# Two-layer conditioned cross-attention on eight cores: row-wise transfers, 128-wide score weights, and normalisation moved behind the projections

**Profile.** How to read it: one execution, slowest core, us unless ns; L and a number is a source line. 1 busy time by engine, 2 the same in 40 slices (tenths; PEclk the granted TensorE clock), 3 DMA queues, 4 the chain that set the end, 5 groups by cost and what they waited for, 6 DMA issues and landing times.

```text
span 178.8 us, 2661 instructions; the slowest of 8 cores (171.4 to 178.8 us)
## 1 busy us (share of the span) xinstructions
PE 112.1 (63%) x1046; PEld 82.7 (46%) x1046; DVE 66.6 (37%) x207; ACT 58.0 (32%) x122; POOL 25.8 (14%) x33
## 2 busy tenths in 40 slices
PE   2400800999999998703609405980039979999983
PEld 2200600568898867402405305750036647667752
DVE  2600530167545059401705403590012775770001
ACT  3100300252022186910503103450013635667750
POOL 8700000029001504040240200010000000000000
PEclk9999975599955599985895855798556999999995
DMA  3899993320000004331342222241111110000000
GB/s 82 195 213 275 148 145 93 128 98 20 0 0 0 0 4 120 102 115 75 112 137 100 80 67 96 71 115 81 81 56 57 54 41 0 4 0 10 0 4 6
DMA packets 3940, 13.34 MB, mean 75 GB/s; under 512 B 666, under 2 KB 2458, under 8 KB 3577
## 3 DMA queue, kind: packets, MB, share of 16 engines
q1 hardware_dynamic: 3929, 13.19, 27.7%
HBM read 10.73 MB, written 2.36 MB: 73 GB/s over the span
## 4 chain that ended last, share of the span: by engine, by line
PE 55%; issue 21%; DMA 16%; DVE 4%; ACT 1%; SPq 1%; DVEq 0%
DMA ctxn<-ctx 16%; PE bank L598 9%; PE bank L652 8%; PE bank L630 7%; PE bank L533 3%; PE bank L525 3%; PE bank L609 2%; PE bank L395 2%; PE bank L425 2%; PE bank L498 2%; PE bank L680 2%; PE bank L547 2%; PE bank L466 2%; PE bank L445 1%; PE bank L440 1%
## 5 line engine op out<-in xcount | busy, mean ns | idle before, releaser
L1090 DVE TENSOR_REDUCE mx<-bank 112x1 f32<-112x500 f32 x48 | 31.3, 674 | 50.9 <-PE bank L598 50.6
L598 PE MATMUL bank<-kst,qblk 128*112 128x500 bf16 x48 | 20.6, 469 | 37.1 <-issue 37.0
L598 PEld LDWEIGHTS bank<-kst,qblk 128*112 128x112 bf16 x48 | 6.5, 148 | 44.0 <-issue 42.8
L630 PEld LDWEIGHTS bank<-qblk,kst 128*125 128x125 bf16 x192 | 19.1, 149 | 6.3 <-issue 4.0
L856 ACT ACTIVATE pd<-bank 125x448 f32<-125x448 f32 x20 | 10.9, 544 | 32.9 <-PE bank L630 32.6
L630 PE MATMUL bank<-qblk,kst 128*125 128x112 bf16 x192 | 20.7, 234 | 0.0
L395 PE MATMUL bank<-pa,ctxn 125*128 125x125 f32 x24 | 5.5, 384 | 21.3 <-DMA ctxn<-ctx 21.3
L395 PEld LDWEIGHTS bank<-pa,ctxn 125*128 125x128 f32 x24 | 4.3, 208 | 23.8 <-DMA ctxn<-ctx 22.2
L721 ACT ACTIVATE ctxT<-bank 128x500 f32<-128x500 f32 x6 | 3.5, 588 | 26.3 <-PE bank L395 26.3
L856 ACT ACTIVATE P0T<-bank 125x448 f32<-125x448 f32 x15 | 8.2, 544 | 6.1 <-PE bank L630 5.9
L652 PE MATMUL bank<-pd,v 125*32 125x112 f32 x160 | 9.7, 281 | 0.0
(11 more groups left out here) (202 smaller groups left out, 204.4 us busy)
## 6 DMA issues: line engine op xcount, KB each, us to landing
kst<-k_scr SPq DMA_DIRECT2D x3, 562.5 KB
ctxn<-ctx SPq DMA_DIRECT2D x2, 750.0 KB
kst<-ones SPq DMA_DIRECT2D x2, 750.0 KB, 23.4
k_scr<-kpc SPq DMA_DIRECT2D x6, 250.0 KB
kst<-k_scr SPq DMA_DIRECT2D x3, 375.0 KB
pd<-D SPq DMA_DIRECT2D x1, 963.0 KB, 31.0
kst<-k_scr SPq DMA_DIRECT2D x5, 187.5 KB
k_scr<-kpc SPq DMA_DIRECT2D x6, 125.0 KB
```

What stands on the lines that cost most here:

```text
L598: mm(bank[maxima_bank(n)][0:W2, 0:CH], qblk[:, b, w, :], kst[b][:, w, c * CH:(c + 1) * CH], start=True, stop=True).then_inc(sem("a_full"), 1)
L630: last = mm(scB[n % 2][0:KP, j * W2:(j + 1) * W2], kst[b][:, w, t * KP:(t + 1) * KP], qblk[:, b, w, :], start=True, stop=True)
L1090: v.tensor_reduce(mx[:, n // NC, n % NC:n % NC + 1], bank[maxima_bank(n)][0:W2, 0:CH], AX.X, ALU.max).then_inc(sem("a_free"), 1)
```

**Starting point.**

| what | value |
| --- | --- |
| measured time, median of 2 runs | 182.7 us (182.02 to 183.38) |
| the profiled execution: its own time / span of its slowest core | 180.54 us / 178.8 us |
| busy of the span: PE / DVE / ACT / POOL | 112.1 / 66.6 / 58.0 / 25.8 us |
| chain that ended last | PE 55%, issue 21%, DMA 16%, DVE 4% |
| DMA over the span | 13.34 MB, mean 75 GB/s |
| granted TensorE clock, cores | 0.806 to 0.870 |
| `maxima` reduction on VectorE (L1090) | 48 of 674 ns |
| exponential on ScalarE (L856) | 20 of 544 ns, 15 of 544 ns, 9 of 545 ns in its three largest groups |
| four context transposes in the chain at 57.16 us (L395) | 0.83 us |
| eight value matmuls in the chain at 170.67 us (L652) | 0.33 us |
| sixteen value matmuls in the chain at 119.44 us (L652) | 0.52 us |
| transfer of the ones, two of 750 KB | issued at 10.74 us, 23.4 us to landing (median) |

**Computes.**

```python
# x (16,56,128); cond (16,128); ctx (16,1500,128); H = 128
# layer 0: attention of x over the raw context, then a small mixture of experts
nx = layer_norm(x, ln_gamma, ln_beta)
w0 = softmax((nx @ Wq0) @ (ctx @ Wk0).T * H**-0.5)
evidence = w0 @ (ctx @ Wv0)
combined = concat(nx, evidence, cond)            # 384 wide
router = softmax(combined @ router_W + router_b)  # 3 experts
h = silu(combined @ e_w1 + e_b1)                  # 3 x 256
routed = sum_e((h @ e_w2 + e_b2) * router)
g = sigmoid(silu(combined @ gate_w1 + gate_b1) @ gate_w2 + gate_b2)
x1 = x + g * (routed @ out_w + out_b)
# layer 1: 16 heads of 8, over the normalised and modulated context
def ada_ln(y, c, W, b):                           # h: y without its mean, over its deviation
    scale, bias = split(silu(c) @ W + b)
    return (1 + scale) * (y - mean(y)) / sqrt(var(y) + eps) + bias
q = ada_ln(x1, cond, Wss_q, bss_q) @ Wq + bq
k, v = split(ada_ln(ctx, cond, Wss_kv, bss_kv) @ Wkv + bkv)
out = softmax(q_h @ k_h.T / sqrt(8)) @ v_h        # for each of 16 heads
return x1 + out @ Wp + bp
```

**Patch.** Five things change together. (1) Contexts are loaded in three column chunks each, rows 0 to 111 and 112 to 124 apart, and the small R weights ahead of them; D is loaded in two parts. A fetch of keys becomes one transfer per slot, each of 16 rows, into every sixth partition of `kst`; only two rows of ones are loaded. (2) `qblk` and `kst` shrink to 98 partitions; each set of query weights is padded to 128 columns and each set of key weights overlaps the next tile, 128 columns wide. (3) From group 1 on, value matmuls of two units run together. (4) The scaled contexts and their second transposes are gone: the raw transposed contexts are projected (weights are still centred), keys are multiplied by the inverse deviation when they leave PSUM, values in ScalarE's copy. For the keys the deviations go to DRAM and come back broadcast to 128 partitions (`rB`). (5) Idle matmuls (bf16, 512 columns) are put between the early steps: 7, 1, 4, 1, 1, 1, 1 of them, where there were 1 and 1. Smaller edits: the maxima are spread by bf16 matmuls, the softmax sums are summed and spread by one matmul in place of two steps, and the selection tile is filled by ScalarE.

```diff
-STEPS += [(n,) for n in range(HALVED * KT, UNITS)]
+STEPS += [(n, n + 1) for n in range(HALVED * KT, UNITS, 2)]
...
-        hn = [sb("hn0", [KP, KT, H]), P0T]
-        hT = [sb("hT0", [128, S]), P0]
-        kr = ctxT
+        rB = [sb(f"rB{b}", [128, S]) for b in range(B)]
+        kr = [sb("kr0", [128, S]), P0]
-        kst = [sb(f"kst{b}", [128, NW, S], BF16) for b in range(B)]
+        kst = [sb(f"kst{b}", [KR, NW, SW], BF16) for b in range(B)]
-        qblk = sb("qblk", [128, B, NW, W2], BF16)
+        qblk = sb("qblk", [KR, B, NW, KW], BF16)      # KR = 98, KW = 128
...
-            def load_context(b):
-                load(f"ctx{b}", ctxn[b][:, :, :], a["ctx"][b].rearrange("(p t) d -> p t d", t=KT))
+            def load_context(b, c):
+                tiles = slice(TPC * c, TPC * c + TPC)
+                for lo, hi in KP_PARTS:                 # (0, 112), (112, 125)
+                    load(f"ctx{b}_{c}", ctxn[b][lo:hi, tiles, :], a["ctx"][b].rearrange("(p t) d -> p t d", t=KT)[lo:hi, tiles, :])
...
-                sp.dma_start(kst[b][SLOTS:128, :, :].rearrange("r w s -> r (w s)").bitcast(I32), a["ones"]).then_inc(sem("ones_loaded"), 16)
+                sp.dma_start(kst[b][MROWS, :, 0:S].bitcast(I32), a["ones"][0:KR - SLOTS, :].rearrange("r (w s) -> r w s", w=NW)).then_inc(sem("ones_loaded"), 16)
...
-                sp.dma_start(kst[b][16 * slots[0]:16 * (slots[0] + n), lo:hi, :].rearrange("p w s -> p (w s)"),
-                             k_scr[b][part][:, lo:hi, :].rearrange("r w s -> r (w s)").unsqueeze(0).broadcast_to((n, 16, (hi - lo) * S))
-                             ).then_inc(sem(f"k_loaded{b}_{lo}"), 16)
+                for slot in slots:
+                    sp.dma_start(kst[b][slot:SLOTS:len(K_PART), lo:hi, 0:S],
+                                 k_scr[b][part].rearrange("(w r) s -> r w s", w=NW)[:, lo:hi, :]).then_inc(sem(f"k_loaded{b}_{lo}"), 16)
...
+                g.dma_start(r_scr[b], rstd[b][:, :]).then_inc(sem(f"r_stored{b}"), 16)
+                pool.wait_ge(sem(f"r_stored{b}"), 16)
+                g.dma_start(rB[b][:, :], r_scr[b].rearrange("p t -> (p t)").unsqueeze(0).broadcast_to((128, S))).then_inc(sem(f"rB_loaded{b}"), 16)
...
+            def idle(n):
+                for _ in range(n):
+                    mm(bank[7][:, 0:512], warm[:, 0:128], warm[:, :], start=True, stop=True)
...
-                fill(u, mm(turn_bank(u)[:, 0:CH], wsc[:, b, 0:H], hT[b][:, c * CH:(c + 1) * CH], start=True, stop=True))
+                fill(u, mm(turn_bank(u)[:, 0:CH], wsc[:, b, 0:H], ctxT[b][:, c * CH:(c + 1) * CH], start=True, stop=True))
...
-                mm(bank[maxima_bank(n)][0:W2, 0:CH], qblk[:, b, w, :], kst[b][:, w, c * CH:(c + 1) * CH],
+                mm(bank[maxima_bank(n)][:, 0:CH], qblk[:, b, w, :], kst[b][:, w, c * CH:(c + 1) * CH],
                    start=True, stop=True).then_inc(sem("a_full"), 1)
...
-                    last = mm(scB[n % 2][0:KP, j * W2:(j + 1) * W2], kst[b][:, w, t * KP:(t + 1) * KP], qblk[:, b, w, :],
+                    last = mm(scB[n % 2][:, j * W2:(j + 1) * W2], kst[b][:, w, t * KP:t * KP + KW], qblk[:, b, w, 0:W2],
                               start=True, stop=True)
...
+            def scale_keys(b, c):
+                u, at = f"k{b}_{c}", slice(c * CH, (c + 1) * CH)
+                dve.wait_ge(*full(u))
+                dve.wait_ge(sem(f"rB_loaded{b}"), 16)
+                v.tensor_tensor(kr[b][:, at].rearrange("k (t p) -> k t p", p=KP), turn_bank(u)[:, 0:CH].rearrange("k (t p) -> k t p", p=KP),
+                                rB[b][:, :].rearrange("k (p t) -> k t p", t=KT)[:, TPC * c:TPC * c + TPC, :],
+                                ALU.mult).then_inc(turn_free[turn(u)[0]], 1)
```

More of the change, by code:

```diff
@@ L41 @@
 MROWS = slice(SLOTS, SLOTS + 2)
+KR = SLOTS + 2
+KW, SW = 128, KP * (KT - 1) + 129
+KP_PARTS = (0, 112), (112, KP)
 VW = 32
@@ L63 @@
 MAXIMA_6 = 2 * MAXIMA_5
-COPY_AT = 1
+COPY_AT = 2
 TAIL = 12
@@ L92 @@
                 + [(KT * g + KT + after, stage, name, g) for g in range(GROUPS)
-                   for after, stage, name in ((4, 2, "sum"), (7, 3, "rs"), (10, 5, "y"))])
+                   for after, stage, name in ((5, 2, "sum"), (9, 5, "y"))])
 TURNS = (["Wqk", "bT"] + [f"cT{b}_{c}" for b in range(B) for c in range(NC)]
-         + ["ss", "wc0", "hT0_0", "hT0_1", "hT0_2"]
-         + ["k0_1", "wc1"] + [f"hT1_{c}" for c in range(NC)] + ["k1_0", "k1_1", "v0_2", "k1_2", "m0"]
+         + ["ss", "wc0", "wc1", "k0_1", "k1_0", "k1_1", "v0_2", "k1_2", "m0"]
          + ["yc" if name == "yc" else f"{name}{k}" for _, _, name, k in BESIDE])
@@ L149, in program @@
         rows = sb("rows", [3 * NF, R_W])
-        ctxn = [sb(f"ctxn{b}", [KP, KT, H]) for b in range(B)]
+        ctxn = [sb(f"ctxn{b}", [128, KT, H]) for b in range(B)]
         xT, center, ident, condT = (pa[:, A_AT[n]] for n in ("xT", "center", "ident", "condT"))
@@ L247, in load, with load_sources @@
                 sp.dma_start(dst, src).then_inc(sem(f"loaded_{name}"), 16)
-            def load_context(b):
-                load(f"ctx{b}", ctxn[b][:, :, :], a["ctx"][b].rearrange("(p t) d -> p t d", t=KT))
+            def load_context(b, c):
+                tiles = slice(TPC * c, TPC * c + TPC)
+                for lo, hi in KP_PARTS:
+                    load(f"ctx{b}_{c}", ctxn[b][lo:hi, tiles, :], a["ctx"][b].rearrange("(p t) d -> p t d", t=KT)[lo:hi, tiles, :])
+            def load_sources(part):
+                lo, hi = D_PARTS[part]
+                load(f"D{part}", pd[:, lo:hi], a["D"][:, lo:hi])
             load("A", pa[:, :], a["A"])
             load("B", pb[:, :], a["B"])
[L254 to L257, removed]
+            load("R", rows[:, :], a["R"])
             for b in range(B):
-                sp.dma_start(kst[b][SLOTS:128, :, :].rearrange("r w s -> r (w s)").bitcast(I32), a["ones"]).then_inc(sem("ones_loaded"), 16)
+                for c in range(NC):
+                    load_context(b, c)
+            load_sources(0)
+            load("C", pc[:, :], a["C"])
+            load("F", pf[:, :], a["F"])
+            load_sources(1)
+            load("E", pe_[:, :], a["E"])
+            for b in range(B):
+                sp.dma_start(kst[b][MROWS, :, 0:S].bitcast(I32), a["ones"][0:KR - SLOTS, :].rearrange("r (w s) -> r w s", w=NW)).then_inc(sem("ones_loaded"), 16)
+            load("G", pg[:, :], a["G"])
             def store(b, part, lo, hi):
@@ L312, in _ @@
             pool.wait_ge(sem("q0T_clear"), 1)
-            g.memset(qblk[96:128, :, :, :], 0.0).then_inc(sem("qblk_clear"), 1)
-            pool.wait_ge(sem("qblk_clear"), 1)
-            g.memset(sel[:, :, :, :], 0.0).then_inc(sem("sel_clear"), 1)
[L316 to L326, removed]
+            for h in range(2):
+                g.memset(mask[h][0:SLOTS, :], float(h)).then_inc(sem("mask_filled"), 1)
+            pool.wait_ge(sem("mask_filled"), 2)
+            for h in range(2):
+                g.memset(mask[h][0:SLOTS // 2, :], 1.0 - h).then_inc(sem("mask_ready"), 1)
+            g.memset(qblk[:, :, :, :], 0.0).then_inc(sem("qblk_clear"), 1)
+            g.memset(sel[:, :, :, :], 0.0).then_inc(sem("sel_clear"), 1)
+            for b in range(B):
+                g.memset(kst[b][:, :, S:SW], 0.0).then_inc(sem("kst_padded"), 1)
+            for b in range(B):
+                g.memset(v1[b][:, :, :, 16:17], 1.0).then_inc(sem("v1_set"), 1)
+                g.memset(v1[b][:, :, :, 17:VW], 0.0).then_inc(sem("v1_set"), 1)
             def third_part(b, c):
@@ L387, in layer_norm_spread, with transposes @@
                 mm(bank[4][:, 0:Q], ya[n][:, 0:1].broadcast_to((Q, 128)), ident[0:Q, 0:Q], start=True, stop=True).then_inc(sem("rB_ready"), 1)
-            def transposes(name, b, c, source):
-                u = f"{name}{b}_{c}"
+            def transposes(b, c):
+                u = f"cT{b}_{c}"
                 wait_free(u)
-                if name == "hT":
-                    pe.wait_ge(sem(f"hn{b}_ready"), c + 1)
+                pe.wait_ge(sem(f"loaded_ctx{b}_{c}"), 32)
                 for j in range(TPC):
-                    last = tr(turn_bank(u)[:, j * KP:(j + 1) * KP], source[:, TPC * c + j, :], ident[0:KP, 0:KP])
+                    last = tr(turn_bank(u)[:, j * KP:(j + 1) * KP], ctxn[b][0:KP, TPC * c + j, :], ident[0:KP, 0:KP])
                 fill(u, last)
+            def idle(n):
+                for _ in range(n):
+                    mm(bank[7][:, 0:512], warm[:, 0:128], warm[:, :], start=True, stop=True)
+            pe.wait_ge(sem("warm_set"), 1)
+            idle(7)
             pe.wait_ge(sem("loaded_A"), 16)
@@ L410, in _ @@
             fill("bT", tr(turn_bank("bT")[0:3 * NF, 0:128], bias_parts[:, :, :].rearrange("p k f -> p (k f)"), ident))
-            mm(bank[7][:, 0:512], warm[:, 0:128], warm[:, :], start=True, stop=True)
-            pe.wait_ge(sem("loaded_ctx0"), 16)
-            transposes("cT", 0, 0, ctxn[0])
+            idle(4)
+            transposes(0, 0)
```

(124 more changed lines are left out.)

109 lines of the change are left out of this document (51 added, 58 removed).

**Estimate beforehand.** Transfers were taken to bound the kernel at the second context and the key fetches, TensorE its last 60 us. Gains 16 + 3 + 24 + 6 less 4 made 45 us; 182.7 - 45 = 138 us, between 127 and 151.

**Outcome.** Change in run time: -32.9%.

The new kernel takes 120.8 us (median of 11 runs, 120.0 to 122.9) where the kernel before takes 180.2 us (median of 10, 178.1 to 183.4): a ratio of 0.671, interval 0.667 to 0.676. Most kernels here have some executions in which cores hold a lower granted clock and end later, so kernels are compared by their medians. The profiled execution took 122.0 us, the span of its slowest core is 120.1 us.

What follows compares the result with a forecast made beforehand.

Steps and rivals of the forecast that it cites:

- the two waits: Second context's landing and TensorE's four stops before keys; transfers were said to bound both, with gains of 16 and 24 us.
- Fetches of the keys: TensorE's four waits before keys: fetches spread over all engines, 78 to about 200 GB/s, waits 36 to 12 us, 24 less.
- The second context: Start of the kernel: with 1.4 MB of ones gone, it lands at about 15 us, not 31.4 us: 16 us less.
- The terms for the rest: Terms beside contexts and fetches: 3 us for second transposes, 6 us for TensorE's tail, 4 us back for costs.
- the second transposes: Context preparation: the second transposes leave the chain, 0.8 us for four, about 3 us saved in all.
- wide weights: Score products in the last 60 us: 128-wide weights may save 0.08 us a unit; with paired values some 6 us.
- paired values: Value matmuls in the tail: sixteen take 0.52 us, two times eight 0.66 us; 0.07 us saved a unit.
- the scaling: Costs: deviations' round trip through DRAM, VectorE pass of about 0.65 us per key chunk, more ScalarE copies: 4 us back.
- The way to the other side: Case of a slower end: the early gain would go and the time be about 187 us; chance 0.01 slower.
- late broadcast of the deviations: Slower case, VectorE's queue: the keys' scaling waits for a late broadcast, ahead of the queries; about 187 us in all.
- pieces into every sixth partition: Slower case, key fetches: 3 KB pieces into every sixth partition run no faster than before; about 187 us in all.
- that rival: Slower case: fetch pieces no faster and keys' scaling held up ahead of the queries; about 187 us, chance 0.01 slower.

**Why the prediction was right in direction, wrong in one cause and too small in size.**

**Main cause.** The kernel before was slow because its largest transfers ran on few of the 16 DMA engines. Two edits of the transfers alone, contexts loaded as 112 and 13 rows in place of 125 and each fetch of keys cut into transfers of 16 rows, took the kernel from 180.2 us to 133.6 us: 46.6 of the 59.4 us that the whole change brings. Everything else in it is worth the other 12.8 us.

**What failed.** The forecast was 138 us, from 127 to 151 us; 120.8 us were measured. The step that missed most is the sum of the terms beside the two waits: they were put at 5 us together and brought 12.8 us. The step whose reason was wrong is the wait for the contexts, which was put down to engines crowded by other bytes and came mainly from the five engines that carry 125 rows.

**Fetches of the keys: right.** The prediction said that few engines carry each fetch, since the DMA share was 0.23 beside four waits of 35.9 us, and that this is worth 24 us. Its own rates give less: 36 us times 78 over 200 GB/s leaves 14 us of waits, 22 us less. With fetches of 16 rows alone the kernel took 154.5 us, 25.7 us less; the waits fell to 14.3 us, and the DMA share rose to 0.87.

**The second context: the amount nearly right, the reason mostly wrong.** The prediction held that the context came late because it shared busy engines with the weights and 1.5 MB of ones, and put the gain at 16 us. With the rows split alone, and every one of those bytes still in the queue, the wait for the contexts ended at 9.7 us and the kernel took 161.5 us, 18.7 us less. With two rows of ones loaded in place of 32 and the contexts whole, the wait became only about 6 us shorter (median of the cores 21.8 us, before 27.8 us), and from 20 to 27 us the DMA share was 0.31, five engines of 16. So the ones did crowd the contexts, but that is the smaller part. That the amount came near was luck. The mean share of 0.89 from 15 to 30 us had hidden the five engines, since it averaged them with others full of ones; in the same trace the share was 0.31 from 26 to 31 us, in the last 5 us of the wait.

The Trainium skill, on its page "DMA: Bandwidth & Descriptors", section "Why a DMA increments its semaphore by 16 and not by 1", says that a transfer is cut over the largest number of engines up to 16 that divides the size of the slowest dimension of both sides. By that rule 125 rows go to 5 engines and 112 rows to 16, and a fetch with a source repeated three times in front of its 16 rows to 3. The trace agrees: 0.31 of 16 engines is 5.0, and 0.18, the share in the kernel before while only fetches ran, is 2.9.

**The terms for the rest: mis-sized, and in part for the wrong reasons.** Three microseconds for the second transposes, 6 us for wide weights and paired values and 4 us back for the scaling made 5 us; 12.8 us were measured.
- Wide weights brought little. With the score weights narrow again the new kernel took 121.7 us, 0.9 us more, though each load went from 102 to 143 ns. The profile shows loads beside matmuls, so a shorter one need not show in the time.
- Projecting the raw contexts gained nothing ahead of the first `maxima` (the first score products of layer 1): on the slowest cores the new kernel reaches it at 56.4 us, the kernel before with the two edits of transfers at 53.4 us. At layer 0's first scores the new one is level, 15.2 against 15.9 us. Then two things hold it up. The scaling of a key chunk takes 1.03 us on VectorE, not 0.65 us, and the chain of waits runs through it: the selection of the queries starts at 53.3 against 47.6 us. And on four of its cores, the slowest among them, the granted clock is 0.66 to 0.68 from 30 to 40 us; they reach the first `maxima` at 56.0 to 57.6 us, the four cores at 1.00 at 53.0 to 53.2 us.
- The idle matmuls gained nothing: without the added ones the kernel took 119.8 us.
- The gain lies behind the first `maxima`, 13.8 us in the profiled executions. From the groups of these two profiles, score products and `maxima` fell from 41.4 to 36.1 us of busy TensorE, value matmuls from 22.6 to 20.4 us, and spreading the maxima in bf16 from 5.0 to 1.8 us. The last of these the prediction put at nothing, although in the kernel before its products stood on the chain of waits with 4.3 us in five pieces; after, 0.66 us in two. Part of each fall can be the higher clock, 0.90 against 0.86. What each is worth in time was not isolated, except for the wide weights.

**The sum.** The prediction started from 182.7 us, where the median over more runs is 180.2 us (2.5 us). The contexts were worth 2.7 us more than said, the fetches 1.7 us more, the two together 2.2 us more than apart, and the rest 7.8 us more: 16.9 us, the distance from 137.7 to 120.8 us. Every deviation pointed one way, and the range reached 11 us below the forecast. A reason that would point this way, argued and not tested by itself: TensorE's granted clock behind the start of the key fetches rose from 0.80 to 0.90 on the slowest core, as its waits went. Durations read at the low clock leave that out.

**The way to the other side.** The late broadcast of the deviations did not come about: the second of them was issued at 41.9 us and took about 5 us, and VectorE used it at 49.7 us. Nor did the pieces into every sixth partition slow the fetches: 187.5 KB landed in 5.3 us (median), and in 7.4 us in the kernel before with the two edits, whose rows lay side by side and whose stores were laid out differently. The scaling on VectorE's queue ahead of the queries, the other half of that rival, did cost time, as told above. Its 187 us is no worked sum: 182.7 us and the 4 us of costs give it only if every gain is left out.

**What to carry to other kernels.**

When TensorE waits for a transfer and the DMA share is a fraction of one, compute that fraction times 16 and look at the row counts. Here a transfer of 125 rows ran at a share of 0.31, and fetches with a source repeated three or two times at 0.18; splitting off the odd rows and dropping the repeat took the kernel from 180.2 to 133.6 us. A mean share near one proves nothing for a single transfer, since other traffic fills the mean (0.89 here): look at the last microseconds ahead of its landing, when the others are done, take away the traffic, or split the transfer. And when long waits go, look at the clock of the work behind them: it went from 0.80 to 0.90 here, a gain that a sum of old durations leaves out.

**What was not expected of the hardware.**

VectorE stood still for 4.4 us at the start of the new kernel. Three operations of it that start at 3.45 to 3.65 us all end at about 7.9 us, when GpSimd's last fill ends. The fills run back to back from 2.98 to 7.90 us (timeline, start us, us, engine):

```profile
3.45 4.48 DVE L941 TENSOR_SCALAR condH<-pa 128x2 f32<-128x2 f32 x1
3.52 4.47 DVE L942 COPY condQ<-pa 128x112 f32<-128x112 f32 x1
...
5.17 1.34 POOL L341 MEMSET v<- 125x1440 f32 x1
...
6.57 1.33 POOL L341 MEMSET v<- 125x1440 f32 x1
```

In the kernel before the same `condH` took 1.04 us and ended at 4.67 us, when GpSimd's fill of `sel` ended; the fills of `v` stood later there. Two operations with one column, just ahead of `condH` in the new kernel, took 0.15 and 0.14 us beside the same fill. The page "SBUF — State Buffer" of the Trainium skill, section "SBUF: two separate sides", calls the pair of ports that VectorE and GpSimd share an exclusive lock, held for a whole instruction. The trace agrees in that the operations end with a fill; but `condH` began beside the fill of `sel`, which ended at 5.00 us, and was held until 7.9 us, over the further fills too. That the ports are the cause was not tested. The wait lies on the chain of waits; it wasn't tried what moving the fills would bring.

The kernel before with only two rows of ones loaded showed, on the slowest core of its profiled execution, a granted clock of 0.50 (1.2 GHz) from 130 to 196 us with TensorE busy almost throughout; from 130 to 160 us, where it was busy all the time:

```profile
130.00:160.00 30.00, 30.00 (x260) 19.23 (x259) 13.04 (x26) 9.96 (x20) 0.00 (x0) 0.50 0.04 17
```

In the same execution two other cores held 1.00 from 130 to 160 us, and the new kernel with equally narrow weights on 98 partitions had means of 0.869 to 0.923 over its cores. So the shape of the weights does not by itself bring this about. What does stays open.
